# Sixteen routed experts computed for their own tokens instead of for all tokens, in a four-stage kernel on one core

## The chip, the cores and the metric

The kernel runs on one core of a Trainium2 chip, as one program with one launch. The metric is the device time of that program in microseconds, lower is better.

## The reference, cut to what matters

The program is two layers of a model: a recurrent (state space) block, a mixture of experts, an attention block and an adapter block, all in fp32. T is 2 x 512 = 1024 tokens of 512 numbers. The change is in the mixture of experts (`_moe_forward`), with 16 routed experts of width 128, the two best of which count for each token, and a shared one of width 512:

```python
gu_s = x2 @ shared_w_gate_up.T
g_s, u_s = jnp.split(gu_s, 2, axis=-1)
shared_out = jax.nn.silu(g_s) * u_s @ shared_w_down.T
probs = jax.nn.softmax(x2 @ gate_w.T, axis=-1)
topk_vals, topk_idx = jax.lax.top_k(probs, TOP_K)          # TOP_K = 2 of 16
topk_vals = topk_vals / jnp.sum(topk_vals, axis=-1, keepdims=True)
combine = jnp.sum(jax.nn.one_hot(topk_idx, NUM_EXPERTS) * topk_vals[..., None], axis=1)
gu = jnp.einsum('th,eih->eti', x2, w_gate_up)              # every expert, every token
g, u = jnp.split(gu, 2, axis=-1)
out_e = jnp.einsum('eti,ehi->eth', jax.nn.silu(g) * u, w_down)
moe_out = jnp.einsum('eth,te->th', out_e, combine)
return (moe_out + shared_out).reshape(orig_shape)
```

x2 is the layernorm of the kernel's first input. `combine` is zero for 14 of the 16 experts of each token.

## The kernel before, in words

The program is a row of phases, each a function that ends in a barrier of all engines: `layernorm_phase` (n0, then again as n1), `small_phase` (the router and the small projections), `ssm_phase`, `moe_phase`, `qkv_phase`, `attention_phase`, `adapter_phase`. Each engine's instructions are written out by hand in order, and semaphores tie the engines. xT is the normalised input turned to features x tokens, kept as two parts: a high one rounded to the fp32r type, and the low rest. A product of two such pairs is three matmuls (`matmul3`, lines 71 to 73): high by high, high by low, low by high. Each streams 512 columns.

`moe_phase` treats the shared expert as four more experts of width 128, so it has 20, in 5 chunks of EB = 4. For each expert e and each half b of the tokens (a "unit") TensorE computes gate into `mo_pg` and up into `mo_pu`, 4 x 3 matmuls each; ScalarE applies Silu (`mo_sgl`, L1296); GpSimd multiplies with the token's weight for that expert (`mo_sgc`, L1320, from `mo_comb`, a row of the combine matrix broadcast from DRAM); VectorE multiplies with up (`mo_af`, L1347); ScalarE and VectorE split that into `mo_a` high and low (L1300, L1350). After four experts, TensorE computes down for the 8 token tiles i of 128 tokens, 4 x 3 matmuls each into `mo_pd`, and VectorE adds to the result x1 (L1357). SyncE's queue loads the weights of each expert (`mo_gu_in` 512 KB, `mo_dn_in` 256 KB), with two buffers; ScalarE and GpSimd (gate/up, L1283 and L1309) or VectorE (down, L1336) split them into high and low.

`small_phase` finds the two best experts of each token, builds the weights, the one-hot matrices and the combine matrix (L432 to L441), turns it on TensorE (L340), copies it (L444) and stores it to DRAM (L313). The n0 layernorm keeps the normalised x in four buffers `xn` (L159, L193), which TensorE turns (L245).

The heart of the order on TensorE before:

```python
for u, (e, b) in enumerate(units):
    for k in range(KD):
        last = matmul3(pe, pg[:, b, :], both(gu, ..., e % 2, k, slice(0, P)), x(k), ...)
    for k in range(KD):
        last = matmul3(pe, pu[:, b, :], both(gu, ..., e % 2, k, slice(P, 2 * P)), x(k), ...)
for i in range(TT):
    for e in range(EB):
        last = matmul3(pe, pd[:, i % 2, :], both(a, ..., e, ...), both(dn, ..., q, e), ...)
```

Of the kernel before, what the change touches and what calls it, by code (L numbers as in the profile page):

```python
# [15 lines left out]
P = 128  # L16
# [18 lines left out]
NE, EB, EC = 20, 4, 5  # L35
# [46 lines left out]
def layernorm_phase(nc, x_dram, xT, ident, x_res, tag, s_acc=None, ahead=None, ident_dram=None):  # L82
# [3 lines left out]
    with ExitStack() as ctx:  # L86
# [4 lines left out]
        xn = sb("xn", [P, 4, DM])  # L91
# [13 lines left out]
        ident_loaded = sem("ident_loaded")  # L105
        half_set, gate_done, prod_done, x_done = sem("half_set"), sem("gate_done"), sem("prod_done"), sem("x_done")
# [41 lines left out]
        def _(act):  # L148
# [34 lines left out]
        def _(dve):  # L183
# [53 lines left out]
        def _(pe):  # L237
            if ident_dram is not None:
                pe.wait_ge(ident_loaded, 16)
            for i in range(TT):  # L240
# [3 lines left out]
                for k in range(KD):  # L244
                    last = pe.transpose(ps[:, i % 4, k * P:(k + 1) * P], xn[:, i % 4, k * P:(k + 1) * P], ident[:])  # L245
# [4 lines left out]
def small_phase(nc, w_small, small_bias, a_log, iota16, w_pieces, xT, ident, wx, wg, dtT, daz_dram, din_dram, comb_dram):  # L250
# [4 lines left out]
    with ExitStack() as ctx:  # L255
# [10 lines left out]
        io = sb("io", [P, 16])  # L266
# [19 lines left out]
        pc = ctx.enter_context(nc.psum_tensor("sm_pc", [P, 2, 512], F32))  # L286
        ld, stored, pe_z, pe_l, tr, ct, w2_done, v_done, links, dt_done, lg_done, max_done, idx_done, gap_done, comb_done = (
            sem(n) for n in ("ld", "stored", "pe_z", "pe_l", "tr", "ct", "w2_done", "v_done", "links", "dt_done", "lg_done",
                             "max_done", "idx_done", "gap_done", "comb_done"))
        lgT_done, lt = sem("lgT_done"), sem("lt")  # L290
        ld_w = [sem(f"ld_w{i}") for i in range(len(pieces))]
        hi_done, lo_done = sem("hi_done"), sem("lo_done")
        scan_done, ct_done, ones_set, dtT_done, u_done, first_set = (sem(n) for n in (
            "scan_done", "ct_done", "ones_set", "dtT_done", "u_done", "first_set"))
# [5 lines left out]
        def _(sp):  # L300
            for dst, src in ((w[:], w_small), (bias[:], small_bias), (alog[:], a_log), (io[:], iota16)):
# [8 lines left out]
            sp.wait_ge(ones_set, 1)  # L310
            sp.dma_start(comb_dram[16:20, :], ones[:]).then_inc(stored, 16)
            sp.wait_ge(ct_done, NB)
            sp.dma_start(comb_dram[0:16, :], combT[:]).then_inc(stored, 16)  # L313
            sp.wait_ge(stored, 16 * 6)

        @block.tensor
        def _(pe):
# [2030 lines left out]
```

## Time and profile before

| what | us |
|---|---|
| median of 3 runs | 1739.62 (1737.88 to 1741.42) |
| the profiled execution, its own time | 1737.97 |
| its span in the trace | 1735.9 |
| TensorE busy | 1594.1 (92% of the span) |
| VectorE busy | 1150.3 (66%) |
| ScalarE busy | 660.9 (38%) |
| GpSimd busy | 822.4 (47%) |
| `moe_phase`: first matmul to last instruction | 924.44 to 1259.21 |

The profile is of one execution. PE is TensorE's matmuls, PEld its weight loads, DVE VectorE, ACT ScalarE, POOL GpSimd, SPq SyncE's queue, on which all DMAs are issued before. "Idle before" an instruction is the time its engine stood still ahead of it, and the arrow names what it waited for. A matmul's duration includes the time until its result has drained, so matmuls in a row overlap: what one costs is the distance between two starts. PEclk is the share of the full 2.4 GHz clock that TensorE was granted.

### The profile page before, as it was taken

To read this page: it belongs to the slowest core of one execution; us is meant where nothing else is said; L and a number is where in the kernel's file an instruction comes from. 1 tells how busy PE (TensorE), PEld (TensorE's weight loads), DVE (VectorE), ACT (ScalarE), POOL (GpSimd) and SP (SyncE) were. 2 spreads that over 40 slices of the span, in tenths; PEclk is the share of its full clock that TensorE was granted. 3 is DMA by queue.
4 is the path that set the end of the run, shared out by engine and by line. 5 is a ranking of instruction groups with operands and counts; after the bars stand their busy time and mean duration, and the time that the engine had idled before them with its cause. 6 is when DMAs were issued, how large, how long until landed. Compare 5 with 4: busy or idle time off the path is not lost. (4 is left out here: it accounts for less than half of the span.)

```text
span 1735.9 us, 26693 instructions
## 1 busy us (share of the span) xinstructions
PE 1594.1 (92%) x8908; PEld 1206.4 (69%) x8908; DVE 1150.3 (66%) x1834; ACT 660.9 (38%) x1194; POOL 822.4 (47%) x650
## 2 busy tenths in 40 slices
PE   4799999999999999999998999999948968898698
PEld 3577788777887778887776888888835634444487
DVE  5798988989888898888963232222268857765132
ACT  4333434343443344443322131131143327766321
POOL 3267666666656667566563241242146123332322
PEclk8899999999999999999999999999969969999899
DMA  3333332332333333233213131221033434442241
GB/s 117 94 110 116 98 107 89 109 115 91 115 91 109 103 119 93 85 109 109 98 37 133 61 118 49 76 96 55 18 138 127 164 99 135 133 146 75 98 139 49
DMA packets 79030, 174.56 MB, mean 101 GB/s; under 512 B 11604, under 2 KB 25620, under 8 KB 78568
## 3 DMA queue, kind: packets, MB, share of 16 engines
q1 hardware_dynamic: 78952, 173.59, 31.4%
q8 instruction: 41, 0.67, 0.2%
q14 instruction: 37, 0.30, 0.0%
HBM read 153.62 MB, written 23.94 MB: 102 GB/s over the span
## 5 line engine op out<-in xcount | busy, mean ns | idle before, releaser
L939 DVE SCALAR_TENSOR_TENSOR ss_cv<-ss_pp,ss_cpar,ss_cv 128x511 f32<-128x511 f32 (+2 forms) x288 | 214.5, 746 | 27.0 <-ACT ss_cv L789 19.5
L959 DVE TENSOR_TENSOR_SCAN ss_Lm<-ss_daz,ss_id 128x1024 f32<-128x1024 f32 x64 | 196.4, 3068 | 0.4
L71 PE MATMUL ss_pp<-xT,wx 128*128 128x512 f32 x384 | 159.2, 415 | 8.6 <-DVE ss_cv L939 4.9
L1990 DVE CUSTOM_DVE_ANT_0 at_junk<-at_p,at_mask 128x128 bf16<-128x128 f32 (+3 forms) x256 | 113.3, 483 | 65.6 <-PE at_p L1771 52.1
L72 PE MATMUL ss_pp<-xT,wx 128*128 128x512 f32 x384 | 151.0, 393 | 0.0
L73 PE MATMUL ss_pp<-xT,wx 128*128 128x512 f32 x384 | 150.5, 392 | 0.0
L1107 POOL TENSOR_TENSOR ss_CD<-ss_din,ss_Cc 128x1024 f32<-128x1024 f32 x48 | 119.9, 2499 | 20.5 <-ACT ss_Cc L809 20.5
L1320 POOL TENSOR_TENSOR mo_sgc<-mo_sgl,mo_comb 128x512 f32<-128x512 f32 x40 | 51.8, 1295 | 153.5 <-ACT mo_sgl L1296 94.8
L1134 POOL TENSOR_TENSOR ss_rstd<-ss_var,ss_half 128x1 f32<-128x1 f32 x64 | 67.3, 1052 | 117.2 <-DVE ss_var L1018 116.6
L1121 POOL TENSOR_TENSOR ss_z<-ss_zf,ss_z 128x512 fp32r<-128x512 f32 x64 | 102.4, 1600 | 28.7 <-ACT ss_z L855 28.6
L1879 ACT ACTIVATE at_PT<-at_p 128x512 f32<-128x512 f32 (+3 forms) x256 | 98.1, 434 | 45.5 <-PE at_p L1790 43.4
L71 PE MATMUL ss_pt<-ss_wo,ss_z 128*128 128x512 f32 x256 | 108.0, 422 | 2.3 <-POOL ss_z L1121 2.3
L789 ACT ACTIVATE ss_cv<-ss_pp,ss_cpar 128x512 f32<-128x512 f32 x96 | 74.0, 771 | 89.6 <-PE ss_pp L73 89.6
L703 PE MATMUL ss_py<-ss_M,ss_xdt 128*64 128x128 f32 x1024 | 101.9, 281 | 0.9 <-DVE ss_M L979 0.9
L71 PE MATMUL ss_pp<-xT,wg 128*128 128x512 f32 x256 | 102.7, 401 | 0.0
L73 PE MATMUL ss_pt<-ss_wo,ss_z 128*128 128x512 f32 x256 | 101.3, 396 | 0.0
L72 PE MATMUL ss_pt<-ss_wo,ss_z 128*128 128x512 f32 x256 | 101.1, 395 | 0.0
L1771 PE MATMUL at_p<-at_KS,at_QS 96*128 96x128 bf16 (+3 forms) x256 | 81.6, 336 | 20.8 <-DMA at_KS<-k_stack 12.8
L73 PE MATMUL ss_pp<-xT,wg 128*128 128x512 f32 x256 | 100.5, 393 | 0.0
L72 PE MATMUL ss_pp<-xT,wg 128*128 128x512 f32 x256 | 100.0, 390 | 0.0
L71 PEld LDWEIGHTS ss_pp<-xT,wx 128*128 128x128 f32 x384 | 72.3, 188 | 37.3 <-issue 14.0
L703 PEld LDWEIGHTS ss_py<-ss_M,ss_xdt 128*64 128x64 f32 x1024 | 67.2, 136 | 43.7 <-issue 31.8
(293 smaller groups left out, 4205.9 us busy)
## 6 DMA issues: line engine op xcount, KB each, us to landing
ss_daz<-daz_dram SPq DMA_DIRECT2D x64, 512.0 KB, 3.9
ss_stage<-w_pieces SPq DMA_DIRECT2D x102, 256.0 KB, 2.7
ss_din<-din_dram SPq DMA_DIRECT2D x48, 512.0 KB, 5.3
mo_comb<-comb_dram SPq DMA_DIRECT2D x20, 512.0 KB, 4.3
mo_gu_in<-w_gu SPq DMA_DIRECT2D x19, 512.0 KB, 5.3
at_QS<-q_stack SPq DMA_DIRECT2D x16, 384.0 KB, 4.9
at_KS<-k_stack SPq DMA_DIRECT2D x16, 384.0 KB, 8.0
mo_dn_in<-w_dn SPq DMA_DIRECT2D x20, 256.0 KB, 4.6
```

The source lines that it names most:

```text
L71: pe.matmul(out, lhs[0], rhs[0], start=start, stop=False)
L72: pe.matmul(out, lhs[0], rhs[1], start=False, stop=False)
L73: return pe.matmul(out, lhs[1], rhs[0], start=False, stop=stop)
L703: last = pe.matmul(dst, xdt[:, j, h * PH:(h + 1) * PH], M[:, j % 2, h, :], start=True, stop=(j == 0))
L789: act.activation(cv[:, m % 2, :], pp[:, m % 2, :], ACT.Identity, scale=cpar[:, m, KC - 1:KC], bias=cpar[:, m, KC:KC + 1]).then_inc(acc, 1)
L939: dve.scalar_tensor_tensor(cv[:, m % 2, i:], pp[:, m % 2, :L - i], cpar[:, m, KC - 1 - i:KC - i], cv[:, m % 2, i:], ALU.mult, ALU.add).the ...
L959: dve.tensor_tensor_scan(Lm[:, j % 2, :], daz[:, j % 2, :], id8[:].rearrange("p h t -> p (h t)"), 0.0, ALU.mult, ALU.add).then_inc(scan, 1)
L1107: pool.tensor_tensor(CD[:, q], din[:, q], Cc[:, b, j * P:(j + 1) * P].unsqueeze(1).to_broadcast([P, HG, P]), ALU.mult).then_inc(cd_d, 1)
L1121: pool.tensor_tensor(z[1][:, j % 2], zf[:], z[0][:, j % 2].bitcast(F32), ALU.subtract).then_inc(zl_d, 1)
L1771: pe.matmul(p1[:, n % 3, 0:(i + 1) * P], QS[q][0:KB, h, i * P:(i + 1) * P], KS[q][0:KB, h, 0:(i + 1) * P], start=True, stop=True).then_inc ...
L1879: act.activation(PT[:, k % PR, off[j]:off[j] + w], p2[:, n % 3, 0:w], ACT.Exp, scale=HD ** -0.5).then_inc(ex_d, 1)
L1990: dve.tensor_tensor_reduce(junk[:, n % 2, 0:c], p1[:, n % 3, 0:c], mask[:, L - c:L], 1.0, NEG, ALU.add, ALU.max, mx[:, w % 2, i, h:h + 1]) ...
```

## The change: what it does

Before the phases proper, the n0 layernorm keeps all 8 tiles of the normalised x (in `s_acc`, which is free then) and stores them to DRAM as `xn_dram`. `small_phase` stores the two indices and two weights per token (`route_dram`) and no longer builds the combine matrix.

`moe_phase` computes only the shared expert as before (4 experts of the old kind, 8 units). Beside that, the tokens are sorted by expert: each expert's (token, choice) pairs are laid out in tiles of 128 places, the last one of each expert partly empty. With 2048 pairs and 16 experts 2048/128 + 15 = 31 tiles (NT) always suffice, and 31 are always computed. VectorE and two small matmuls work out the place of each pair (`counts`, `places`) and the expert of each tile (`owners`). GpSimd scatters the token numbers to `slot_dram` with 16 indirect DMAs of 128 numbers each, SyncE loads the list back, TensorE turns it, and then GpSimd gathers the rows of x for each tile from `xn_dram` with one indirect DMA per tile (128 rows of 2 KB, 3 buffers).

Per tile t, TensorE turns the 128x512 gathered tile (`turn`, 4 transposes), multiplies it with the expert's raw fp32 weights (`gate_up`, 4 plain fp32 matmuls of 256 columns, gate and up together), turns the 128x128 activation (`turn_act`), and computes down in three fp32r passes one tile later (`down`). ScalarE copies the turned tile (`keep_x`), does Silu, and rounds the activation and the down weights; VectorE multiplies, makes the two low parts, and copies the result (`keep_y`). SyncE reads the tile's expert number from SBUF, loads that expert's weights (512 + 256 KB, 7 buffers), and stores the result tile to `y_dram` (256 KB). At the end GpSimd gathers the result rows back for each pair, 16 indirect DMAs of 128 rows of 2 KB, while TensorE does the down product of the shared expert, and VectorE adds them with their weights.

```diff
-NE, EB, EC = 20, 4, 5
+NR, EB = 16, 4
+NT = 2 * T // P + NR - 1
+NW, NX, NY = 7, 3, 3
...
@@ layernorm_phase, sync
+            if keep:
+                for i in range(TT):
+                    sp.wait_ge(xn_done[i % 2], i // 2 + 1)
+                    sp.dma_start(xn_dram[i * P:(i + 1) * P, :], xn[:, i, :]).then_inc(xn_kept, 16)
+                sp.wait_ge(xn_kept, 16 * TT)
...
@@ small_phase, sync
-            sp.wait_ge(ct_done, NB)
-            sp.dma_start(comb_dram[0:16, :], combT[:]).then_inc(stored, 16)
-            sp.wait_ge(stored, 16 * 6)
+            sp.wait_ge(routed, 1)
+            sp.dma_start(route_dram, route[:].rearrange("p i r -> p (i r)")).then_inc(stored, 16)
+            sp.wait_ge(stored, 16 * 5)
...
@@ moe_phase, sync
+            def routed(t):
+                n = t + EB
+                s = n % NW
+                if n >= NW:
+                    if n - NW < EB:
+                        sp.wait_ge(dnl, n - NW + 1)
+                        sp.wait_ge(gul if n - NW else first_low, n - NW if n - NW else 2)
+                    else:
+                        sp.wait_ge(dt_p, t - NW + 1)
+                e = sp.value_load(owner_u[0:1, t:t + 1], min_val=0, max_val=NR - 1)
+                sp.dma_start(raw_gu[:, s, :], w_gu[bass.ds(e, 1)].rearrange("a p n -> p (a n)")).then_inc(ld_w[s], 16)
+                sp.dma_start(raw_dn[:, s, :], w_dn[bass.ds(e, 1)].rearrange("a p n -> p (a n)")).then_inc(ld_w[s], 16)
...
+            for t in range(NW - EB):
+                routed(t)
+            sp.wait_ge(sent, 16 * 2 * TT)
+            sp.dma_start(slots[:], slot_dram.rearrange("(s p) o -> s (p o)", p=P)).then_inc(ld_slot, 16)
+            for t in range(NW - EB, NT):
+                routed(t)
+                if t >= NW - 1:
+                    keep(t - NW + 1)
...
@@ moe_phase, tensor
+                for k in range(KD):
+                    last = pe.transpose(px[:, t % 2, k * P:(k + 1) * P], xg[:, t % NX, k * P:(k + 1) * P], ident[:])
+                last.then_inc(xt_p, 1)
...
+                for k in range(KD):
+                    last = pe.matmul(pg[:, t % 2, 0:2 * P], xgT[:, t % 2, k * P:(k + 1) * P],
+                                     raw_gu[:, n % NW, k * 2 * P:(k + 1) * 2 * P], start=k == 0, stop=k == KD - 1)
+                last.then_inc(gt_p, 1)
...
+            for t in range(NT):
+                if t + 1 < NT:
+                    gate_up(t + 1)
+                turn_act(t)
+                if t + 2 < NT:
+                    turn(t + 2)
+                if t:
+                    down(t - 1)
+            down(NT - 1)
+            pe.wait_ge(dnl, EB)
+            pe.wait_ge(al_d, len(units))
+            pe.wait_ge(y_d, NT)
...
@@ moe_phase, scalar
+            for t in range(NT):
+                high_down(t)
+                if t + 1 < NT:
+                    silu(t + 1)
+                high_act(t)
+                if t + 2 < NT:
+                    keep_x(t + 2)
...
@@ moe_phase, gpsimd
+            low(1)
+            low(2)
+            pool.wait_ge(at_done, 1)
+            pool.wait_ge(none_st, 16)
+            for n, (i, j) in enumerate(pairs):
+                pool.indirect_dma_start(slot_dram, bass.IndirectOffsetOnAxis(ap=at_u[:, j * TT + i:j * TT + i + 1], axis=0),
+                                        tok[:, i:i + 1], None).then_inc(sent, 16)
+                if n == TT - 1:
+                    low(3)
+            pool.wait_ge(slot_d, 1)
+            for t in range(NT):
+                if t >= NX:
+                    pool.wait_ge(xt_p, t - NX + 1)
+                pool.indirect_dma_start(xg[:, t % NX, :], None, xn_dram,
+                                        bass.IndirectOffsetOnAxis(ap=slot_u[:, t:t + 1], axis=0)).then_inc(got[t % NX], 16)
+            for s in range(NY):
+                pool.wait_ge(y_st[s], 16 * len(range(s, NT, NY)))
+            for n, (i, j) in enumerate(pairs):
+                if n >= NG:
+                    pool.wait_ge(f_add, n - NG + 1)
+                pool.indirect_dma_start(yg[n % NG], None, y_dram,
+                                        bass.IndirectOffsetOnAxis(ap=at_u[:, j * TT + i:j * TT + i + 1], axis=0)).then_inc(back[n % NG], 16)
...
@@ moe_phase, vector
+            for t in range(NT):
+                low_tile(t)
+                if t + 1 < NT:
+                    weigh(t + 1)
+                low_act(t)
+                if t:
+                    keep_y(t - 1)
+            keep_y(NT - 1)
```

TensorE's program of the changed kernel, where the units of the shared expert end and the tiles begin (`mo_px` are transposes of gathered tiles, `mo_pg` from `mo_raw_gu` the plain fp32 products, `mo_pu` from `mo_act_t` the transposed activation, `mo_pd` from `mo_rdn` the routed down product):

```order
L75 MATMUL mo_pu<-xT,mo_gu 128x512
L1332 MATMUL mo_px<-ident,mo_slots 128x32
L1282 MATMUL mo_px<-ident,mo_xg 128x128 x8
L1293 MATMUL mo_pg<-mo_raw_gu,mo_xgT 128x256 x8
L1302 MATMUL mo_pu<-ident,mo_act_t 128x128
L1282 MATMUL mo_px<-ident,mo_xg 128x128 x4
L1293 MATMUL mo_pg<-mo_raw_gu,mo_xgT 128x256 x4
L1302 MATMUL mo_pu<-ident,mo_act_t 128x128
L1282 MATMUL mo_px<-ident,mo_xg 128x128 x4
L73 MATMUL mo_pd<-mo_rdn,mo_aT 128x512
L74 MATMUL mo_pd<-mo_rdn,mo_aT 128x512
L75 MATMUL mo_pd<-mo_rdn,mo_aT 128x512
```

Before, the first down product of four experts stood behind the last `mo_pu` here, and 16 more experts followed; now the tiles follow at once, and the shared down product stands behind the last tile.

GpSimd's program of the changed kernel in the same phase (`slot_dram` the scatters, `mo_xg` from `xn_dram` the gathers of x, the rest the gathers of results):

```order
L1430 TENSOR_TENSOR mo_gu<-mo_raw_gu,mo_gu 128x1024 x2
L1438 DMA slot_dram<-mo_par,mo_at_u 4096x1 x8
L1430 TENSOR_TENSOR mo_gu<-mo_raw_gu,mo_gu 128x1024
L1438 DMA slot_dram<-mo_par,mo_at_u 4096x1 x8
L1446 DMA mo_xg<-xn_dram,mo_slot_u 128x512 x31
L1453 DMA mo_sgl<-y_dram,mo_at_u 128x512 x2
L1453 DMA mo_af<-y_dram,mo_at_u 128x512 x2
L1453 DMA mo_xg<-y_dram,mo_at_u 128x512 x3
```

Before, this queue held one split of gate/up weights and two products with the combine row per expert, and no DMA at all; now it holds 63 DMAs.

## Rows read from the trace of the kernel before

**Rows 1.** The page: the span, and TensorE's busy time, share and instructions.

```profile
span 1735.9 us, 26693 instructions
PE 1594.1 (92%) x8908; PEld 1206.4 (69%) x8908; DVE 1150.3 (66%) x1834; ACT 660.9 (38%) x1194; POOL 822.4 (47%) x650
```

**Rows 2.** Busy by engine in a stretch of the moe phase, PEclk, DMA share, GB/s.

```profile
991.00:1245.00 254.00, 251.25 (x1106) 207.09 (x1106) 72.94 (x107) 59.37 (x92) 75.03 (x46) 1.00 0.22 71
```

**Rows 3.** Waits in 917 to 1260: us in total, times, longest.

```profile
PE mo_pg L71 <- DVE mo_gu L1330: 6.3, 1, 6.3
```

**Rows 4.** Timeline (start, us, instruction) at the moe phase's start, first down product, end.

```profile
924.44 0.76 PE L71 MATMUL mo_pg<-xT,mo_gu 128*128 128x512 f32 x1 [6.32 <-DVE mo_gu L1330]
...
970.39 0.39 PE L73 MATMUL mo_pu<-xT,mo_gu 128*128 128x512 f32 x1
970.61 0.39 PE L71 MATMUL mo_pd<-mo_dn,mo_a 128*128 128x512 f32 x1
...
1258.52 0.69 DVE L1357 TENSOR_TENSOR x<-mo_pd,x 128x512 f32<-128x512 f32 x1 [2.03 <-PE mo_pd L73]
```

**Rows 5.** Timeline of TensorE in the ssm phase: transposes, then plain fp32 products.

```profile
130.68 0.60 PE L673 MATMUL ss_pt<-ident,ss_xc 128*128 128x128 f32 x4
131.04 0.48 PE L71 MATMUL ss_pt<-ss_wo,ss_z 128*128 128x512 f32 x1
...
145.00 1.02 PE L693 MATMUL ss_ps<-ss_Xw,ss_Bt 128*128 128x512 f32 x2
145.95 1.09 PE L703 MATMUL ss_py<-ss_M,ss_xdt 128*64 128x128 f32 x16
```

**Rows 6.** Busy by stretch: times of full DMA load, the last two columns matter.

```profile
28.00:30.00 2.00, 2.00 (x6) 1.52 (x5) 0.98 (x2) 0.65 (x2) 2.00 (x2) 0.50 0.94 301
30.00:32.00 2.00, 2.00 (x6) 1.52 (x6) 0.00 (x0) 1.92 (x4) 1.88 (x3) 0.50 1.05 403
...
1264.00:1268.00 4.00, 0.00 (x0) 0.00 (x0) 3.71 (x8) 0.63 (x1) 2.52 (x3) 0.50 1.03 358
```

**Rows 7.** Groups by shape, ScalarE and VectorE: busy us, mean ns, idle before.

```profile
L1879 ACT ACTIVATE at_PT<-at_p 128x512 f32<-128x512 f32 x64 | 37.8, 591 | 16.3 <-PE at_p L1790 15.1
L1879 ACT ACTIVATE at_PT<-at_p 128x128 f32<-128x128 f32 x64 | 17.8, 279 | 15.6 <-PE at_p L1790 15.3
L1357 DVE TENSOR_TENSOR x<-mo_pd,x 128x512 f32<-128x512 f32 x40 | 27.2, 689 | 65.5 <-PE mo_pd L73 65.5
```

**Rows 8.** Instructions on the tile mo_gu_in: count, duration min/median/max in ns.

```profile
L1229 SPq DMA_DIRECT2D mo_gu_in<-w_gu x19: 328/430/432, 921.7 to 1204.2; - x19
L1309 POOL TENSOR_TENSOR mo_gu<-mo_gu_in,mo_gu x19: 2396/2401/2468, 929.6 to 1217.4; 128x1024 fp32r<-128x1024 f32 x19
```

**Rows 9.** The page's DMA issues: count, KB each, median us to landing.

```profile
out<-ad_res SPq DMA_DIRECT2D x8, 256.0 KB, 2.0
```

**Rows 10.** Timeline at the ends of the n0 layernorm and of the small phase.

```profile
18.23 0.54 DVE L193 TENSOR_SCALAR n_xn<-n_x,n_mv,n_rstd 128x512 f32<-128x512 f32 x1
...
20.15 0.69 DVE L199 TENSOR_TENSOR xT<-n_ps,xT 128x512 fp32r<-128x512 f32 x1 [0.18 <-ACT xT L164]
...
21.68 0.33 SPq L302 DMA_DIRECT2D sm_w<-w_small  x1
...
52.88 0.32 SPq L313 DMA_DIRECT2D comb_dram<-sm_combT  x1
55.85 0.36 SPq L554 DMA_DIRECT2D ss_cpar<-conv_par  x1
```

**Rows 11.** Timeline of GpSimd at the start of the ssm phase.

```profile
55.85 3.51 POOL L1084 MEMSET s_acc<- 128x4096 f32 x1 [15.49 <-POOLq L60]
```

**Rows 12.** Instructions of VectorE's line 930: duration min/median/max ns, first and last start.

```profile
L930 DVE CAST ss_id<-ident x8: 207/212/3492, 56.0 to 60.1; 128x128 bf16<-128x128 f32 x8
```

**Rows 13.** Busy by stretch: granted clock after an idle spell, and in attention.

```profile
924.00:930.00 6.00, 5.56 (x14) 4.38 (x15) 4.99 (x4) 1.94 (x3) 0.42 (x1) 0.51 0.91 344
...
1480.00:1500.00 20.00, 17.34 (x134) 7.30 (x135) 13.92 (x54) 13.53 (x33) 5.59 (x5) 0.91 0.45 135
```

More of the change, by code:

```diff
@@ new lines, in _ @@
+            pe.wait_ge(ld_slot, 16)
+            pe.transpose(px[:, 1, 0:32], slots[:], ident[0:32, 0:32]).then_inc(slot_t, 1)
+            pe.wait_ge(slot_d, 1)
+            pe.wait_ge(sl_d, len(units))
+            pe.wait_ge(af_d, len(units))
+            turn(0)
+            turn(1)
+            gate_up(0)
+            for t in range(NT):
[6 more added lines that the diff above has]
+                    down(t - 1)
@@ L1289, in _ @@
-            high(0, 0, 0)
-            high(0, 0, 1)
-            def one(c, q):
-                for u, (e, b) in enumerate(units):
-                    act.wait_ge(gp, UN * c + u + 1)
-                    act.wait_ge(sc_d, UN * c + max(u - 1, 0))
-                    act.activation(sgl[:, b, :], pg[:, b, :], ACT.Silu).then_inc(sl_d, 1)
-                    act.wait_ge(af_d, UN * c + u + 1)
-                    if u == 0:
-                        act.wait_ge(dp, TT * c)
-                    act.activation(a[0][:, e, b * L:(b + 1) * L], af[:, b, :], ACT.Copy).then_inc(ah_d, 1)
-                    if b == 1 and not (isinstance(c, int) and c == EC - 1 and e >= EB - 2):
-                        high(c, q, e + 2)
@@ new lines, in high_down @@
+            def high_down(t):
+                n = t + EB
+                act.wait_ge(ld_w[n % NW], loads(n))
+                if t >= 2:
+                    act.wait_ge(dt_p, t - 1)
+                act.activation(rdn[0][:, t % 2, :], raw_dn[:, n % NW, :], ACT.Copy).then_inc(rdh_d, 1)
+            high(0)
+            high(1)
+            for u, (e, b) in enumerate(units):
+                act.wait_ge(gp, u + 1)
+                act.wait_ge(af_d, max(u - 1, 0))
+                act.activation(sgl[:, b, :], pg[:, b, :], ACT.Silu).then_inc(sl_d, 1)
+                act.wait_ge(af_d, u + 1)
+                act.activation(a[0][:, e, b * L:(b + 1) * L], af[:, b, :], ACT.Copy).then_inc(ah_d, 1)
+                if b == 1 and e + 2 < EB:
+                    high(e + 2)
@@ L1312, in _ @@
-            low(1, 1)
-            def one(c, q):
-                for u, (e, b) in enumerate(units):
-                    if b == 0:
-                        pool.wait_ge(ld_cb[e % 2], 8 * (EB * c + e - e % 2) + 16)
-                    pool.wait_ge(sl_d, UN * c + u + 1)
-                    pool.wait_ge(af_d, UN * c + max(u - 1, 0))
-                    pool.tensor_tensor(sgc[:, b, :], sgl[:, b, :], comb[:, e % 2, b * L:(b + 1) * L], ALU.mult).then_inc(sc_d, 1)
-                    if b == 1 and not (isinstance(c, int) and c == EC - 1 and e >= EB - 2):
-                        low(EB * c + e + 2, e % 2)
@@ new lines, in counts @@
+            def counts():
+                dve.wait_ge(ranked, 1)
+                then(dve.tensor_copy(count[:], px[:, 0, TT * NR:(TT + 1) * NR]))
+                then(dve.tensor_scalar(tiles[:], count[:], float(P), 1.0, ALU.is_gt, ALU.add))
+                for c in range(2, TT):
+                    then(dve.scalar_tensor_tensor(tiles[:], count[:], float(c * P), tiles[:], ALU.is_gt, ALU.add))
+                then(dve.tensor_tensor_scan(upto[:], allone[:, 0:NR], tiles[:], 0.0, ALU.mult, ALU.add))
@@ new lines, in places @@
+            def places():
+                then(dve.tensor_tensor(before[:], upto[:], tiles[:], ALU.subtract))
+                then(dve.scalar_tensor_tensor(place[:], before[:].unsqueeze(1).to_broadcast([P, TT, NR]), float(P),
+                                              px[:, 0, 0:TT * NR].rearrange("p (i e) -> p i e", i=TT), ALU.mult, ALU.add))
+                for j in range(2):
+                    then(dve.tensor_tensor(pick[:, j], oh[:, j], place[:], ALU.mult))
+                then(dve.tensor_reduce(at[:], pick[:], AX.X, ALU.add))
+                dve.tensor_copy(at_u[:], at[:].rearrange("p j i -> p (j i)")).then_inc(at_done, 1)
```

421 lines of the change are left out of this document (259 added, 162 removed).

## The prediction, made before the changed kernel ran

> **What bounds it now.** I read the page first: TensorE is busy for 92% of the span [rows 1]. Then the moe phase by stretch: in 254 us TensorE is busy for 251 at full clock while no other engine passes 73 us, and DMA is at 0.22 [rows 2]. Of the waits in that phase TensorE has one long one, 6.3 us ahead of its first product [rows 3]. So this phase is as long as its matmuls: from 924.44 to the last VectorE add, 1258.52 + 0.69 = 1259.2, which is 334.8 us [rows 4]. 20 experts x 2 halves x 24 products are 960, 5 x 8 x 12 down products 480; 1440 x 0.227 = 327 us. The 0.227 comes from the timeline: two neighbours start at 970.39 and 970.61, and 960/5 = 192 products took 970.61 - 924.44 = 46.2 us, of which some 2.5 are the slow clock at the start. What leaves TensorE here leaves the time, until something else is as long.
>
> **Shared expert.** The first 8 units stay as they are: 46.2 us [rows 4]. The products with the combine row on GpSimd and the zeroing of the result go, and were hidden behind TensorE.
>
> **One routed tile on TensorE.** A plain fp32 product of 512 columns shows as two records, and 0.95 us pass from its start to the next line's (145.00 to 145.95) [rows 5]. Half of that for 256 columns, four times: 1.90. Four transposes take 131.04 - 130.68 = 0.36, one 0.09, the three down passes 3 x 0.227 = 0.68. Sum 3.03 us. But `gate_up` of the next tile waits for `keep_x`, and ScalarE comes to that only after Silu and the rounding of the activation: 0.2 until the product has drained, 0.28 + 0.28 + 0.59 for the three [rows 7], and some 0.15 for the hand-overs, 1.5 us in which TensorE has 1.13 of work. Period by engines: 1.90 + 1.50 = 3.4 us. ScalarE has about 1.8 us of work per tile and VectorE about as much (0.69 [rows 7] for the copy of the result, as much for the low weights, two small ones): neither binds.
>
> **One routed tile by DMA.** It moves 512 + 256 KB of weights, a gathered 256 KB and a stored 256 KB, 1.31 MB. Under full load the 16 engines moved 301, 358 and 403 GB/s [rows 6], so 4.35, 3.66 or 3.25 us. I take 3.7 us as the period, the middle of these and a little over the 3.4 of the engines; the seven weight buffers hide latency but not rate. 31 x 3.7 = 114.7 us. Bounds 3.03 and 4.35. The Trainium skill, "DMA: Bandwidth & Descriptors", section Bandwidth, states that about 358 GB/s per core is what HBM gives, below what the fabric could; by it a tile takes 3.66 us, and the stretch at 403 GB/s speaks against it as a hard limit. SyncE issues three DMAs per tile, 3 x 0.43 = 1.3 us [rows 8], and reads an expert number, for which no row has a price; only if the read took over 2.4 us would it bind. The same page, section Latency and other measured facts, puts the floor of such a read near 0.6 us.
>
> **An indirect DMA on GpSimd, s.** No row shows one. Below, an issue by SyncE costs 0.43; above, GpSimd takes 2.40 for a 128x1024 subtraction [rows 8]. One index for each of 128 partitions is more than a plain issue and less than 1024 elements in each; half of the upper row is a 128x512 operation, and I take s = 1.3. Landing: 2.0 us for 256 KB stored to DRAM [rows 9], 2.4 with a queue behind others.
>
> **The gap ahead of the tiles.** Unit 1 ends near 938.0 (8 units of 5.45, the first 2.6 longer). After it stand the split of the next weights and then `places`, six short VectorE operations: the places are known near 944. GpSimd scatters 8 times (10.4), splits weights once (2.4), scatters 8 times (10.4): 967.4. Then landing 2.4, list load 2.4, turn and copy 0.7, first gather 1.3 + 2.4, turn and `keep_x` 1.2: the first `gate_up` starts at 977.8, 7.2 us after the units' end. Bounds: 1.5 with s = 0.43, and 27 with s = 2.4. After such an idle spell the clock is at half: in 924 to 930 it was 0.51 and 14 products took 5.56 us instead of 3.2 [rows 13]; I add 2.4. The split of the last shared weights stands in the scatters; it must be done at 959.8, and is at 957.
>
> **The tail.** After the last tile's down (1.0 with drain) come the copy 0.7, the store 2.4, then 16 gathers 20.8, landing 2.4, and the last add 0.75: 28.0 us. Beside it TensorE does the 96 shared down products, 21.8 us, whose tail would be 25.8: the lower bound. With s = 2.4 it is 45.7.
>
> **Other phases.** In n0 the stores of x hide but the last: xn is written at 18.23 + 0.54, + 0.43 + 2.0 = 21.2, against 20.84 when the last VectorE operation ends now: +0.4 us [rows 10]. The small phase loses the chain from the one-hot matrices to `combT`: its last store is issued at 52.88 and the next phase starts 2.97 later; the route store is ready sooner and goes behind four others, near 50.1: -2.8 [rows 10]. Sum -2.4. The ssm, attention and adapter phases are not touched.
>
> **Sum.** 46.2 + 7.2 + 1.9 (first `gate_up`) + 114.7 + 28.0 + 2.4 = 200.4 instead of 334.8: -134.4; with -2.4, -136.8. The profiled execution took 1737.97, so 1601.2; the median of the runs shown stands 1.65 higher: **1603 us**. All low bounds (3.03 per tile, s = 0.43) make the phase 169.3: 1572. With every bound high (4.35, s = 2.4) it is 258.1: 1661.
>
> **Rivals.**
> *A. Indirect DMAs are dear (s over 1.8).* GpSimd issues 63, of which 32 are in the open, so each us of s costs 32 to 33 us, and from s = 3.7 on the gathers bind the tiles too, 64 per us. s = 2.4 gives 1639, s = 3.7 gives 1682. **The slower end:** from s = 4.6 the gain is gone (1682 + 64 x 0.9 = 1740), and s = 6 gives 1829. The place is GpSimd's queue, one software-made list of 128 rows after another. For it: no such DMA is in the trace, and of eight equal VectorE conversions of 0.21 us the one issued beside a GpSimd fill of 3.51 us took 3.49 [rows 11, 12]: the two can shut each other out. Against: VectorE's operations in the tiles are 0.7 us at most. The Trainium skill, "SBUF — State Buffer", section SBUF: two separate sides, states the same lock from the other side: while VectorE runs a two-port operation GpSimd can't write the descriptors of its DMAs. By that rule a gather is late by one VectorE operation, s = 1.3 + 0.7 = 2.0 and 1603 + 23 = 1626; the row agrees that they exclude one another, but has no DMA in it.
> *B. The clock falls in the tiles.* TensorE would be busy for 3.03 of 3.7 us. In attention, 17.34 of 20 us busy ran at a mean clock of 0.91 [rows 13], so short falls are likely there too. If it stayed at half throughout, its work would be 2 x 3.03 = 6.1 us per tile and cover all waits: 31 x 2.4 = +74, 1677.
> *C. DMA is slower than that.* The full-load rows are short and have mostly reads in few streams; here two queues and stores mix for 110 us. At 200 GB/s a tile takes 6.5 us: +88, 1691. For it: nothing in the trace holds over 300 GB/s for long. Against: nothing needed it.
> *D. The change doesn't do what it says:* the tile count might not fall with the routing. It doesn't have to: 31 is fixed.
>
> **Chances.** Forecast (1572 to 1630) 0.62; A below s = 4.6 0.17; A beyond it 0.04; B 0.08; C 0.09. Low 1575, high 1670, which leaves out about 2 in 10: A beyond s = 3.3, most of C, part of B. A measurement here tells 0.2% (3.5 us) from nothing. Faster 0.95, same 0.01, slower 0.04.
>
> **What would show it.** Right: the moe phase starts where it did less 2.4 us and takes about 200; tiles follow at 3.7 us with DMA share over 0.9 and over 330 GB/s; plain fp32 records 0.24 us apart; GpSimd's DMAs at 1.3 us; a TensorE gap of 7 us before the first tile. Wrong: DMA share under 0.8 in the tiles with `gate_up` waiting for ScalarE (then 3.4, and 1594); `gate_up` waiting for gathers (A); PEclk under 0.8 (B); phases other than these moving by over 3 us.

## The result, and the profile after

The changed kernel took 1603.19 us in the median of 4 runs (1600.2 to 1608.1), the kernel before 1739.28 beside it: a ratio of 0.922, with a 95% interval of 0.919 to 0.924. The forecast was 1603. The profiled execution took 1600.2 us, with a span of 1598.4.

The page's first lines (against [rows 1]):

```profile
span 1598.4 us, 25885 instructions
PE 1436.8 (90%) x8249; PEld 1071.9 (67%) x8249; DVE 1144.9 (72%) x1879; ACT 654.9 (41%) x1230; POOL 797.7 (50%) x657
```

TensorE lost 157 us of work, the span 137.5. The moe phase on the timeline, against [rows 4]: first product, last product of the shared gate and up, first `gate_up` of a tile, the last tile's down, and the last add.

```profile
921.76 0.76 PE L73 MATMUL mo_pg<-xT,mo_gu 128*128 128x512 f32 x1 [6.23 <-DVE mo_gu L1471]
...
975.29 0.39 PE L75 MATMUL mo_pu<-xT,mo_gu 128*128 128x512 f32 x1
...
989.83 1.49 PE L1293 MATMUL mo_pg<-mo_raw_gu,mo_xgT 128*128 128x256 f32 x3
...
1091.89 0.50 PE L73 MATMUL mo_pd<-mo_rdn,mo_aT 128*128 128x512 f32 x1 [0.66 <-DVE mo_aT L1526]
...
1119.88 0.75 DVE L1576 SCALAR_TENSOR_TENSOR x<-mo_sgl,mo_route,x 128x512 f32<-128x512 f32 x1 [0.70 <-DMA mo_sgl<-y_dram,mo_at_u]
```

Beside the terms of the prediction these marks give:

| part | predicted us | measured us |
|---|---|---|
| phase starts earlier by | 2.4 | 924.44 - 921.76 = 2.7 |
| shared units | 46.2 | 975.29 - 921.76 = 53.5 |
| gap to the first `gate_up` | 7.2 | 989.83 - 975.29 = 14.5 |
| first `gate_up` and 31 tiles | 116.6, and 2.4 for the clock | 1091.89 - 989.83 = 102.1 |
| tail | 28.0 | 1120.63 - 1091.89 = 28.7 |
| phase | 200.4 | 198.9 |
| phases after it | 0 | 477.8 against 476.7: +1.1 |

So the total is right because two misses cancel: 14.6 us too little ahead of the tiles, 16.9 too much in them. Each needs its cause.

**Ahead of the tiles.** GpSimd on the timeline, 942 to 981 us; the last column is how long it was idle before the instruction.

```profile
942.47 1.20 POOL L1438 DMA_INDIRECT slot_dram<-mo_par,mo_at_u  x1 [2.58 <-DVE mo_at_u L1504]
943.98 1.04 POOL L1438 DMA_INDIRECT slot_dram<-mo_par,mo_at_u  x1 [0.30 <-issue]
945.32 0.96 POOL L1438 DMA_INDIRECT slot_dram<-mo_par,mo_at_u  x1 [0.30 <-issue]
946.58 0.96 POOL L1438 DMA_INDIRECT slot_dram<-mo_par,mo_at_u  x1 [0.30 <-issue]
947.85 1.06 POOL L1438 DMA_INDIRECT slot_dram<-mo_par,mo_at_u  x1 [0.30 <-issue]
949.21 1.16 POOL L1438 DMA_INDIRECT slot_dram<-mo_par,mo_at_u  x1 [0.30 <-issue]
950.68 0.96 POOL L1438 DMA_INDIRECT slot_dram<-mo_par,mo_at_u  x1 [0.30 <-issue]
959.61 0.97 POOL L1438 DMA_INDIRECT slot_dram<-mo_par,mo_at_u  x1 [7.97 <-issue]
960.60 2.35 POOL L1430 TENSOR_TENSOR mo_gu<-mo_raw_gu,mo_gu 128x1024 fp32r<-128x1024 f32 x1
963.12 0.98 POOL L1438 DMA_INDIRECT slot_dram<-mo_par,mo_at_u  x1 [0.17 <-issue]
...
969.46 0.95 POOL L1438 DMA_INDIRECT slot_dram<-mo_par,mo_at_u  x1 [0.30 <-issue]
973.81 0.96 POOL L1438 DMA_INDIRECT slot_dram<-mo_par,mo_at_u  x1 [3.40 <-issue]
975.08 0.95 POOL L1438 DMA_INDIRECT slot_dram<-mo_par,mo_at_u  x1 [0.30 <-issue]
980.27 0.98 POOL L1446 DMA_INDIRECT mo_xg<-xn_dram,mo_slot_u  x1 [4.24 <-DVE mo_slot_u L1560]
```

Most scatters are 0.96 us (a few up to 1.20) and 0.30 of issue, s = 1.26, close to the 1.3 taken. But after seven of them GpSimd stands still for 7.97 us, and after seven more for 3.40. Behind the first pause stands `low(3)`, and TensorE waits for it; then it works at half clock for 3 us (0.50 in 963 to 966). Its two other long waits there are for the list of slots and the first gathered rows:

```profile
963.00 0.79 PE L73 MATMUL mo_pg<-xT,mo_gu 128*128 128x512 f32 x1 [6.17 <-POOL mo_gu L1430]
```

```profile
PE mo_px L1282 <- DMA mo_xg<-xn_dram,mo_slot_u: 8.1, 2, 6.8
PE mo_px L1332 <- DMA mo_slots<-slot_dram: 3.8, 1, 3.8
```

**In the tiles.** Busy by stretch: us, PE, PEld, DVE, ACT, POOL, then granted clock, DMA share and GB/s.

```profile
980.00:990.00 10.00, 2.17 (x9) 1.80 (x10) 0.00 (x0) 0.60 (x1) 3.82 (x4) 0.50 0.97 337
990.00:1000.00 10.00, 9.23 (x39) 7.34 (x38) 2.86 (x8) 4.15 (x11) 2.57 (x3) 0.83 0.38 127
1020.00:1060.00 40.00, 39.59 (x198) 30.94 (x197) 23.15 (x49) 20.08 (x48) 11.40 (x13) 1.00 1.04 409
```

One tile on the timeline, from TensorE's turn of an activation to the next one's, without the rows between that don't bear on it:

```profile
1040.53 0.27 PE L1302 MATMUL mo_pu<-ident,mo_act_t 128*128 128x128 f32 x1
1040.64 0.60 PE L1282 MATMUL mo_px<-ident,mo_xg 128*128 128x128 f32 x4
1040.73 0.28 ACT L1386 ACTIVATE mo_sgt<-mo_pg 128x128 f32<-128x128 f32 x1 [1.31 <-PE mo_pg L1293]
1040.91 0.27 ACT L1393 ACTIVATE mo_aT<-mo_pu 128x128 fp32r<-128x128 f32 x1
1041.00 0.47 PE L73 MATMUL mo_pd<-mo_rdn,mo_aT 128*128 128x512 f32 x1
...
1041.28 0.60 ACT L1379 ACTIVATE mo_xgT<-mo_px 128x512 f32<-128x512 f32 x1
...
1041.54 0.40 PE L75 MATMUL mo_pd<-mo_rdn,mo_aT 128*128 128x512 f32 x1
...
1041.98 1.96 PE L1293 MATMUL mo_pg<-mo_raw_gu,mo_xgT 128*128 128x256 f32 x8
...
1043.78 0.27 PE L1302 MATMUL mo_pu<-ident,mo_act_t 128*128 128x128 f32 x1
```

A tile takes 1043.78 - 1040.53 = 3.25 us, not 3.7. `gate_up` follows the last down pass by 0.44 us where neighbours are 0.23 apart: 0.21 us of waiting for `keep_x`, which ends at 1041.88. And all the while the 16 DMA engines are at a share of 1.04 with 409 GB/s. Which of the two sets 3.25, the hand-over between TensorE and ScalarE or the bytes, the profile alone doesn't say: both look full.

### The profile page after: what moved, and what is told of

It is laid out like the page before. It is cut to its first block and busy times, and to the rows that moved or that the text cites. A ratio compares the mean times of both kernels' runs of the same rounds, so it can differ in the third digit from the quotient of the medians.

```text
span 1598.4 us, 25885 instructions
## 1 busy us (share of the span) xinstructions
PE 1436.8 (90%) x8249; PEld 1071.9 (67%) x8249; DVE 1144.9 (72%) x1879; ACT 654.9 (41%) x1230; POOL 797.7 (50%) x657
## 5 line engine op out<-in xcount | busy, mean ns | idle before, releaser
L835 ACT ACTIVATE ss_ysq<-ss_y 128x512 f32<-128x512 f32 x64 | 40.0, 625 | 113.8 <-PE ss_py L709 78.4
```

## Experiments ahead of the tiles

Theory: the space for the descriptors of GpSimd's DMAs (the lists of what to move) holds seven scatters, and they are slow to finish behind 2.4 MB of weights that SyncE issues at 946.9 to 950.8. Rivals are in the expectations. Medians are a weak guide here: the phases behind the moe phase, whose code no experiment touches, took 473.4 (e5) to 480.7 us (e12) in the traces of the changed kernel and its variants. So each verdict rests on marks inside the moe phase. They have a spread too: in the four traces whose program ahead of the tiles is the same (the changed kernel, e5, e10, e12) the first `gate_up` starts at 988.8 to 992.5, and 14.8 to 16.4 us behind the last scatter.

**e1_ring_half**

```diff
-    nc = bacc.Bacc("TRN2", target_bir_lowering=False, num_devices=1, dynamic_dma_scratch_size=1024)
+    nc = bacc.Bacc("TRN2", target_bir_lowering=False, num_devices=1, dynamic_dma_scratch_size=512)
```

 Rival (engines alone): the pause comes from the busy DMA engines whatever the space is; then it stays before the eighth scatter and the time stays within 1 us of 1603.2.

1606.98 us (ratio 0.924, 0.923 to 0.926). GpSimd on its timeline:

```profile
946.15 0.96 POOL L1438 DMA_INDIRECT slot_dram<-mo_par,mo_at_u  x1 [0.30 <-issue]
951.38 0.97 POOL L1438 DMA_INDIRECT slot_dram<-mo_par,mo_at_u  x1 [4.26 <-issue]
952.65 0.96 POOL L1438 DMA_INDIRECT slot_dram<-mo_par,mo_at_u  x1 [0.30 <-issue]
953.92 1.26 POOL L1438 DMA_INDIRECT slot_dram<-mo_par,mo_at_u  x1 [0.30 <-issue]
959.92 0.96 POOL L1438 DMA_INDIRECT slot_dram<-mo_par,mo_at_u  x1 [4.74 <-issue]
```

**e2_hold**

```diff
-            for t in range(NW - EB):
-                routed(t)
             sp.wait_ge(sent, 16 * 2 * TT)
             sp.dma_start(slots[:], slot_dram.rearrange("(s p) o -> s (p o)", p=P)).then_inc(ld_slot, 16)
+            for t in range(NW - EB):
+                routed(t)
```

> SyncE issues the weights of tiles 0 to 2 only after all 16 scatters have landed and the slots are being read back. Theory: the 2.4 MB of weights issued at 947 to 951 us are what the scatters queue behind; without them the scatters go at 1.27 us each without a pause (done at about 965 instead of 975), the 6.2 us wait of TensorE before the seventh shared unit shrinks to under 1 us, and the first gate_up comes at 979 to 984 instead of 989.8: 1593 to 1598 us. Rival (the pause is GpSimd's own, from the number of scatters alone): it stays at 8 us before the eighth scatter, and the weights come later still: 1603 to 1610 us.

1600.01 us (0.919, 0.917 to 0.921). The pauses didn't go, they shrank:

```profile
951.48 0.96 POOL L1438 DMA_INDIRECT slot_dram<-mo_par,mo_at_u  x1 [0.31 <-issue]
957.07 0.97 POOL L1438 DMA_INDIRECT slot_dram<-mo_par,mo_at_u  x1 [4.62 <-issue]
...
967.20 0.96 POOL L1438 DMA_INDIRECT slot_dram<-mo_par,mo_at_u  x1 [0.30 <-issue]
971.62 0.97 POOL L1438 DMA_INDIRECT slot_dram<-mo_par,mo_at_u  x1 [3.46 <-issue]
```

With DMA otherwise idle a batch of seven still costs a pause of 4.62 us, and of the 7.97 the weights are 3.35. The first scatter lands 2.5 us after its issue at 943.3, the seventh 5.0 us after its issue at 951.5, near 956.5, and the eighth is issued at 957.1: the pause lasts until the batch has landed, not until one place is free. It is the same in the changed kernel, where the seventh lands 8.3 us after 950.7, near 959.0, and the eighth goes at 959.6. TensorE's wait fell from 6.2 to 2.8 us, and the first `gate_up` came at 988.5, not 979 to 984: the last scatter went only 2.2 us earlier (972.9), and SyncE now issues the weights of tiles 0 to 6 from 976.5 to 988.3, around the first gather at 978.3, which took 6.6 us to land. That start lies within the spread of unchanged kernels. My expectation was half right: the pause has a part of its own that I hadn't allowed for.

**e3_low3**

```diff
-                if n == TT - 1:
+                if n == 4:
                     low(3)
```

> low(3), the subtraction on GpSimd that the seventh shared unit waits for, stands behind 5 scatters instead of 8. Theory: the 6.2 us wait of TensorE at 957 us came only from its place behind the pause; now it ends at about 951.5 and the wait is gone, with the clock that fell after it: the units end about 7 us earlier (at 970 instead of 977). But the scatters still pause behind the weight loads, so that the last lands at about 973 to 977 and part of the gain turns into a longer wait before the first tile: gain 1 to 6 us in all, 1597 to 1602 us, best guess 1600. Rival: the end of the scatters alone sets the first tile (they end as before): 1603 us, nothing gained.

1600.8 us (0.920, 0.918 to 0.922). TensorE's wait for `low(3)` is gone and it is busy without a break in 940 to 960:

```profile
940.00:960.00 20.00, 20.00 (x90) 16.58 (x89) 13.01 (x20) 5.57 (x9) 10.67 (x9) 1.00 0.49 119
960.00:970.00 10.00, 8.65 (x39) 6.82 (x37) 2.08 (x3) 2.42 (x4) 6.48 (x7) 1.00 0.01 0
```

The shared units end 7 us earlier. But the last scatter is issued at 975.32 as before (975.08), and the first `gate_up` starts at 990.4: nothing gained by the trace, the rival's reading. (The median came out at the theory's guess of 1600, within the spread named above.) TensorE's 6 us stall in the units was no cost of its own. The scatters end the wait for the tiles, whatever TensorE does meanwhile.

**e4_gather_first**

```diff
+            for i in range(2):
+                sp.wait_ge(got[i], 16)
             for t in range(NW - EB, NT):
                 routed(t)
```

> SyncE waits for the first two gathered tiles before it issues the weights of tiles 3 to 6. Theory: the first gather took 6.2 us to land because 3 MB of weights were issued just ahead of it (0.97 share of the DMA engines busy at 337 GB/s in 980 to 990 us); alone it lands in about 2.5 us, the first gate_up comes 3 to 4 us earlier (986 instead of 989.8), and since the weights of tiles 3 to 6 then come 3 to 5 us later while tiles 0 to 2 take 10 us, little of it is lost at tile 3: 1599 to 1602 us. Rival: the tiles' stretch is bound by the bytes, so whatever the gathers win the weights lose at tile 3 or later: 1603 us.

1599.04 us (0.919, 0.917 to 0.921). The first gather lands in 3.8 us instead of 6.1. The last scatter is issued 1.1 us later than in the changed kernel and the first `gate_up` still comes 1.4 us earlier, at 988.4: about 2.5 us for the order, less than the 3 to 4 expected, and no wait for weights appears in the tiles. The 12.2 us from the last scatter to the first `gate_up` lie clear of the 14.8 to 16.4 above. Little of it reached the end: the last add ended at 1120.53 against 1120.63, since the first 16 products of `gate_up`, at the lowered clock, took 6.16 us instead of 5.43. A gain of the whole isn't shown.

**e8_early** puts these together and starts the scatters sooner.

```diff
-                if u == 2:
+                if u == 1:
                     places()
-                elif u == 3:
+                elif u == 2:
                     owners()
...
             low(1)
-            low(2)
...
-                if n == TT - 1:
+                if n == 1:
+                    low(2)
+                elif n == 6:
                     low(3)
...
-            for t in range(NW - EB):
-                routed(t)
+            routed(0)
             sp.wait_ge(sent, 16 * 2 * TT)
...
+            for t in range(1, NW - EB):
+                routed(t)
+            for i in range(2):
+                sp.wait_ge(got[i], 16)
             for t in range(NW - EB, NT):
                 routed(t)
```

> The whole gap before the tiles: places and owners are worked out one shared unit earlier, two scatters go ahead of low(2) and five between it and low(3); only tile 0's weights are loaded before the scatters have landed, tiles 1 and 2 right behind the read of the slots, and tiles 3 to 6 after the first two gathers. Theory (what kept the first tile was the end of the scatters, 16 of them in batches of seven, and the weights ahead of the gathers): scatters 935 to 968 us, slots turned at 972, first gate_up at 976 to 980 instead of 989.8: 1589 to 1594 us. Rival: the weights of tiles 3 to 6, now issued later, hold the fourth to seventh tile for what was gained: 1596 to 1600 us.

1587.08 us (0.913, 0.911 to 0.915), better than expected and 16 us under the changed kernel's first figure; the trace accounts for 11.7 of them. GpSimd waits for its next split of weights where it would else wait for space, and pauses only once:

```profile
946.54 0.96 POOL L1440 DMA_INDIRECT slot_dram<-mo_par,mo_at_u  x1 [0.30 <-issue]
949.52 2.39 POOL L1433 TENSOR_TENSOR mo_gu<-mo_raw_gu,mo_gu 128x1024 fp32r<-128x1024 f32 x1 [2.02 <-ACT mo_gu L1374]
952.08 1.26 POOL L1440 DMA_INDIRECT slot_dram<-mo_par,mo_at_u  x1 [0.16 <-issue]
...
959.96 0.97 POOL L1440 DMA_INDIRECT slot_dram<-mo_par,mo_at_u  x1 [0.30 <-issue]
964.05 0.96 POOL L1440 DMA_INDIRECT slot_dram<-mo_par,mo_at_u  x1 [3.12 <-issue]
965.32 1.05 POOL L1440 DMA_INDIRECT slot_dram<-mo_par,mo_at_u  x1 [0.30 <-issue]
```

The last scatter goes at 965.3, 9.8 us earlier, and the first `gate_up` at 978.0, 11.8 earlier; the last add ends at 1109.0 instead of 1120.6. The tiles still take 3.25 us. So the end of the scatters sets the gap before the tiles, with a chain behind it: from the last scatter to the first `gate_up` are 14.8 us in the changed kernel and 12.7 here, as short as in e4, whose order of gathers and weights this kernel has too.

## Experiments in the tiles

**e5_swap**

```diff
-                turn_act(t)
                 if t + 2 < NT:
                     turn(t + 2)
+                turn_act(t)
...
-                high_act(t)
                 if t + 2 < NT:
                     keep_x(t + 2)
+                high_act(t)
```

> TensorE turns the tile after next before it turns the activation, and ScalarE copies it (keep_x) before the activation's high part. After: a tile takes 3.25 us, of which TensorE waits 0.21 us for keep_x and works 3.04. Theory (the two engines' hand-over sets the pace): the wait goes and a tile takes 3.04 to 3.10 us: 30 times 0.15 to 0.21 is 4.5 to 6.3 us, 1597 to 1599 us, at 423 to 431 GB/s for the 1.31 MB of a tile. Rival (the bytes): 408 GB/s at a full share of the DMA engines is the ceiling, 3.21 us a tile; the wait for keep_x turns into one for weights or for gathered rows: 1602 to 1603 us.

1593.82 us (0.917, 0.915 to 0.919).

**e6_half_bytes** (from the fourth tile on, `raw_gu` takes 512 of 1024 columns and `raw_dn` 256 of 512)

```diff
-                sp.dma_start(raw_gu[:, s, :], w_gu[bass.ds(e, 1)].rearrange("a p n -> p (a n)")).then_inc(ld_w[s], 16)
-                sp.dma_start(raw_dn[:, s, :], w_dn[bass.ds(e, 1)].rearrange("a p n -> p (a n)")).then_inc(ld_w[s], 16)
+                cg, cd = (2 * HALF, DM) if n < NW else (HALF, DM // 2)
+                sp.dma_start(raw_gu[:, s, 0:cg], w_gu[bass.ds(e, 1), :, 0:cg].rearrange("a p n -> p (a n)")).then_inc(ld_w[s], 16)
+                sp.dma_start(raw_dn[:, s, 0:cd], w_dn[bass.ds(e, 1), :, 0:cd].rearrange("a p n -> p (a n)")).then_inc(ld_w[s], 16)
```

> From the fourth tile on half of each weight's columns are loaded (the products use what older loads left in the other half, so that the output isn't the reference's): 0.92 MB a tile instead of 1.31. Theory (hand-over): a tile still takes 3.25 us, at 283 GB/s and a DMA share of about 0.75: 1603 us less at most 1. Rival (the bytes bound it): a tile falls to about 3.0 to 3.1 us: 1597 to 1599 us.

1596.43 us (0.919, 0.916 to 0.921), two runs.

**e7_half_bytes_swap** (both edits)

> Both edits, the order of the second-last run and half the columns of each weight (not the reference's output). It shows what TensorE needs for a tile when neither keep_x nor the bytes hold it: 3.04 us (both theories): 1597 us. If the run with the order alone is at 3.2 and this one at 3.04, the bytes are the ceiling; if both are at 3.04, they are not.

1593.66 us (0.917, 0.914 to 0.921), two runs. The stretch 1020 to 1060 in e5, e6 and e7, in this order:

```profile
1020.00:1060.00 40.00, 40.00 (x207) 32.15 (x207) 22.91 (x52) 21.01 (x51) 11.78 (x13) 1.00 1.04 409
```

```profile
1020.00:1060.00 40.00, 39.56 (x197) 30.64 (x196) 23.07 (x51) 20.98 (x50) 12.22 (x13) 1.00 0.90 285
```

```profile
1020.00:1060.00 40.00, 40.00 (x207) 31.85 (x205) 22.40 (x51) 21.11 (x51) 11.87 (x13) 1.00 0.92 291
```

GpSimd's gathers keep the tiles' time: 3.245 us apart on average in the changed kernel (1005.82, 1009.06, 1012.31) and with fewer bytes (1007.20, 1010.44, 1013.69), 3.135 apart with the other order, with all bytes (1006.95, 1010.09, 1013.22) and with fewer (1006.16, 1009.30, 1012.43). So the hand-over set 3.25 us, not the bytes: 30% fewer bytes left the period as it was, and taking `keep_x` ahead makes TensorE busy for 40.00 of 40 us, and it then needs 3.135, a little over the 3.04 I had reckoned. By the gathers that is 30 x 0.11 = 3.3 us; from the first `gate_up` to the last down product are 99.7 us instead of 102.6. With all bytes 3.135 us a tile would need 418 GB/s, and the stretch shows 409 as before. The difference came out of the lead of the prefetch: a tile's down weights issued near 1001, 1022, 1041 and 1057 land after 5.7, 7.4, 9.0 and 9.6 us in e5, and after 6.1, 7.5, 7.6 and 7.3 in the changed kernel. With 31 tiles the lead lasted. The medians of e5 and e6 fell by more (9 and 7 us) than their tiles explain. In e6 the phases behind the moe phase took 474.9 us instead of 477.8, in code that is the same, which is scatter. Its first `gate_up` came 2.2 us earlier, and part of that has a cause: the loads of tiles 3 to 6, issued around the first gathers, are halved too, and the first gather landed in 3.5 us instead of 6.1, as in e4.

The DMA share is worth a look: with 30% fewer bytes it fell only from 1.04 to 0.90. Its height says that packets were in hand, not that bytes were the limit.

**e11_more_bytes**

```diff
+                if n >= NW:
+                    i, m = (n - NW) % 3, (n - NW) // 3
+                    if m:
+                        sp.wait_ge(ld_x[i], 16 * m)
+                    sp.dma_start(extra[:, i, :], w_dn[bass.ds(e, 1)].rearrange("a p n -> p (a n)")).then_inc(ld_x[i], 16)
```

> From the fourth tile on each tile's down weights are loaded once more, into a buffer that nobody reads: 1.57 MB a tile instead of 1.31. Theory (the DMA engines' ceiling is near what the profile showed, 409 GB/s at a full share): a tile takes 1.57 MB / 409 GB/s = 3.85 us once the prefetched weights are used up, instead of 3.24: up to 28 tiles by 0.6, 10 to 17 us slower than the unedited kernel. If a tile stays at 3.24 us the ceiling lies above 485 GB/s, and if it takes 4.4 us, at 358 GB/s.

1616.96 us (0.928, 0.926 to 0.931), two runs. Waits and stretch:

```profile
PE mo_pg L1302 <- DMA mo_raw_dn<-w_dn: 11.7, 19, 0.8
```

```profile
1040.00:1080.00 40.00, 33.19 (x164) 25.45 (x163) 17.79 (x43) 17.68 (x42) 13.98 (x11) 1.00 1.04 407
```

Gathers at 1047.69, 1051.53 and 1055.39: 3.85 us a tile, as worked out from 1.57 MB at 409 GB/s. That is the ceiling, and 1.31 MB need 3.21 us of it: the changed kernel's tiles, at 3.245, take 1% more time than the bytes would.

**e9_early_swap** (the edits of e8 and e5) and **e12_control**, the changed kernel unedited, on one chip:

> The edits of the earlier-scatters run and of the order run together. The tiles go at 3.13 us instead of 3.24 (30 times 0.11 is 3.3 us) and the first gate_up comes at 978 instead of 989.8 (11.8 us). Theory (the two lie in series): 15 us under the unedited kernel beside it, 1582 to 1590 us. Rival (with less time before the tiles and a shorter period the prefetch of weights runs dry, since a tile's 1.31 MB at 409 GB/s take 3.20 us): tiles at 3.20 to 3.25 us, 12 us under it.

> The changed kernel itself, unedited, on the chip of the runs that follow: 1603.2 us on its first chip; 1597 to 1606 us here. It is what the runs beside it are compared with.

The control took 1604.98 us (0.921, 0.919 to 0.923), e9 1591.88 (0.914, 0.912 to 0.915): 13 us under it, where 15 were expected in series. e8 is at a ratio of 0.913 on its own chip, so the order brings nothing more there. TensorE's waits in e9:

```profile
1064.70 1.99 PE L1296 MATMUL mo_pg<-mo_raw_gu,mo_xgT 128*128 128x256 f32 x8 [1.03 <-DMA mo_raw_dn<-w_dn]
1070.16 2.82 PE L1296 MATMUL mo_pg<-mo_raw_gu,mo_xgT 128*128 128x256 f32 x8 [2.22 <-DMA mo_raw_dn<-w_dn]
```

Gathers are 3.135 us apart up to 1063, faster than 409 GB/s can follow (3.21), and the lead of the prefetch, short since tiles 1 to 6 are loaded late in this version, is used up then: down weights issued from 1040 to 1060 land after 8.8, growing to 13.3 us, and the DMA share stays at 0.97 or more until 1072. 3.3 us of waits, and a `gate_up` at a lowered clock behind them (2.82 us instead of 1.97), give back what the order won. That is the rival, with its effect at the end and not throughout.

## Experiment in the tail

**e10_tail**

```diff
-                    last = matmul3(pe, pd[:, i % 2, :], both(a, slice(None), e, slice(i * P, (i + 1) * P)),
-                                   both(dn, slice(None), e), e == 0, e == EB - 1)
+                    last = pe.matmul(pd[:, i % 2, :], a[0][:, e, i * P:(i + 1) * P], dn[0][:, e, :], start=e == 0, stop=e == EB - 1)
```

> The shared experts' down product of the tail is made in one pass instead of three (the parts low by high and high by low are left out, not the reference's output): 7.3 us of TensorE instead of 21.8. Theory (the 16 result gathers at 1.27 to 1.5 us each on GpSimd set the tail): last add at most 0.5 us earlier, within 1 us of the unedited kernel beside it. Rival (TensorE's 21.8 us set it): the last add comes up to 10 us earlier.

1602.28 us (0.920, 0.918 to 0.922) beside the control's 1604.98. From the first result gather to the end of the last add are 1124.50 - 1098.78 = 25.7 us, in the control 1121.81 - 1096.22 = 25.6. Two thirds of TensorE's work there is gone and the tail is as long: TensorE doesn't set it, and GpSimd issues its 16 gathers with no more than 0.31 us between them.

## Why the prediction was right, and where only in sum

- **Other phases (-2.4).** Right within noise. n0 ends 0.3 later (predicted 0.4) and the small phase's last store is issued at 49.39 (predicted 50.1), so that the next phase starts at 52.35, 3.50 us earlier than before; net of n0 that phase is 3.8 shorter (predicted 2.8). At the moe phase's first product 2.7 of it are left. No run takes these parts singly.
- **s = 1.3.** Right: mostly 0.95 to 0.96 busy and 0.30 of issue. Rival A didn't come. The Trainium skill's rule on which its cheaper form rested ("SBUF — State Buffer", section SBUF: two separate sides) would have made s 2.0; in the tiles, with VectorE busy for 23 of 40 us, the gathers took 0.946 on average, so no run shows a delay of that size; whether any of VectorE's operations there is one that the rule means isn't shown. The reverse, VectorE slowed beside a GpSimd operation, does show: one 128x512 subtraction took 2.48 us instead of 0.69 while GpSimd's `low(2)` ran (937.97).
- **"GpSimd scatters 8 times ..., 8 times: 967.4".** The step that failed ahead of the tiles. It priced a scatter by what GpSimd is busy with and took the queue behind it as endless. It holds seven; the end was 976.0, and with it the list of slots, the gathers and the split weights that TensorE waits for came later. Shared units +7.3, gap +7.3. e1 shows the space, e2 that 3.35 us of the first pause come from the weights, e3 that the stall in the units costs nothing more, e4 that the order of gathers and weights is worth about 2.5 to the first `gate_up`. Why a batch frees its space only together stays open.
- **"I take 3.7 us as the period".** The step that failed in the tiles. Among 301, 358 and 403 GB/s [rows 6] the highest was right, and I called the middle one likely. The engines' 3.4, too, was a little high (3.25), since ScalarE's operations overlap: `high_act` starts 0.18 us after Silu, which is busy for 0.28. The right form was the larger of 3.25 and 1.31 MB / 409 GB/s = 3.21 us. The page whose 358 GB/s I used, "DMA: Bandwidth & Descriptors" of the Trainium skill, says in its section Bandwidth also that this is the share with both cores of a pair streaming, and that a lone core reached 425 GB/s on 16 MB. One core runs here: the 409 agree with that sentence, and I had weighed the wrong one.
- **Clock, 2.4 us.** The clock was at half ahead of the tiles and at 0.83 in 990 to 1000, as expected after an idle spell, but the time is no term of its own in the table: first `gate_up` and 31 tiles at 3.25 would be 102.6, and 102.1 were measured, the last tile being shorter. Rival B didn't come (1.00 in the tiles).
- **Tail, 28.0.** Right: 28.7, and not bound by TensorE (e10), which leaves the gathers, as said.
- **C and D.** DMA wasn't slower but faster than taken; the number of tiles was fixed.
- **Range.** 1575 to 1670 was wide enough for either miss alone: with the gap as measured and the tiles as taken it would have been 1618, the other way round 1586.

## What to carry to other kernels

A queue of software-made DMAs has a depth: count how many are in flight at once, ask when the last one of a full queue finishes and what else is loading then, and put work that GpSimd owes to others ahead of the point at which it fills. A DMA share at 1.0 and a busy TensorE can stand side by side without either being the wait that ends last; take away bytes, or the hand-over, and see which moves the period. When a sum comes out right, compare its terms all the same: here two of them were off by about 15 us each, and the first one was open to be won back (11.7 us by the trace of e8, 1587 us in its median).

## What the runs showed that I had not expected

- Seven scatters of 128 single words fit with a scratch size of 1024 and three with 512; the pause then lasts until all of the batch have landed (4.6 us with DMA idle, 8.0 beside weights). Gathers of 2 KB rows in the tail, 1.25 to 1.5 us apart, show no such pause with 1024 and at most 0.9 us with 512. Why scatters free their space only together stays open.
- 407 GB/s, reads and writes mixed, held for 60 us (e11, 1020 to 1080). A full share isn't always that rate: in 1060 to 1080 the changed kernel shows 376 GB/s at a share of 1.02.
- An expert number is read by SyncE in 0.27 us (0.26 to 0.73), under the floor of about 0.6 us that the Trainium skill, "DMA: Bandwidth & Descriptors", section Latency and other measured facts, gives; the measurement decides, and it wasn't near to binding.
